# Layer normalization of each image piece issued in pairs of steps between VectorE's maxima, and the text's jobs moved to the end of their supertile

**Profiler page.** How to read it: one execution, slowest core, us unless ns; L and a number is a source line. 1 busy time by engine, 2 the same in 40 slices (tenths; PEclk the granted TensorE clock), 3 DMA queues, 4 the chain that set the end, 5 groups by cost and what they waited for, 6 DMA issues and landing times.

```text
span 9027.4 us, 202150 instructions
## 1 busy us (share of the span) xinstructions
PE 7736.8 (86%) x47971; PEld 3282.6 (36%) x47971; DVE 7662.2 (85%) x36497; ACT 5493.8 (61%) x13569; POOL 6400.9 (71%) x6660
## 2 busy tenths in 40 slices
PE   6888888888888889888788888888988888888873
PEld 3343333333333333333333333333433333333331
DVE  5888888888888888888788888888888888888873
ACT  2556666666566666666566666666666666666652
POOL 0367777777677777777767777777777777777777
PEclk8999999999999999999899999999999999999986
DMA  4243443445433433434633434433463333333332
GB/s 98 58 116 111 115 119 112 117 115 129 121 102 113 118 113 113 117 113 114 144 93 111 118 113 114 118 112 114 121 137 94 112 111 113 111 112 112 111 106 82
DMA packets 579094, 1009.39 MB, mean 112 GB/s; under 512 B 240313, under 2 KB 359036, under 8 KB 577660
## 3 DMA queue, kind: packets, MB, share of 16 engines
q0 software_dynamic: 315392, 856.06, 33.6%
q1 hardware_dynamic: 262396, 138.57, 6.2%
HBM read 948.35 MB, written 45.71 MB: 110 GB/s over the span
## 4 chain that ended last, share of the span: by engine, by line
PE 33%; DVE 29%; POOL 19%; issue 16%; SPq 1%; ACT 1%; DVEq 1%; DMA 1%; ACTq 0%; POOLq 0%
POOL gathered L786 19%; DVE mxp L1150 8%; PE bank L1530 7%; PE bank L1651 7%; PE bank L1681 5%; PE bank L1555 5%; DVE gathered L1086 4%; DVE shared L1282 3%; PE bank L1573 2%; DVE xd L1086 2%; PE bank L1609 2%; DVE shared L1277 2%; DVE p L1301 1%; DVE oneh L1318 1%; DVE picked L1320 1%
## 5 line engine op out<-in xcount | busy, mean ns | idle before, releaser
L786 POOL DMA_INDIRECT gathered<-in_table,idx x6656 | 6400.7, 962 | 2611.4 <-issue 2043.2
L914 ACT ACTIVATE probs<-bank 128x512 f32<-128x512 f32 x5408 | 3158.3, 592 | 2455.7 <-PE bank L1681 2348.1
L1150 DVE TENSOR_REDUCE mxp<-bank 128x1 f32<-128x512 f32 (+1 forms) x5824 | 3470.5, 636 | 523.2 <-PE bank L1555 448.8
L1555 PE MATMUL bank<-key_stack,query_stack 96*128 96x512 bf16 (+1 forms) x5824 | 2068.9, 375 | 922.4 <-DVE mxp L1150 810.8
L882 ACT ACTIVATE gathered<-gathered,gv 128x128 f32<-128x128 f32 x6656 | 2352.0, 392 | 175.6 <-DVE gv L1132 158.8
L1681 PE MATMUL bank<-query_stack,key_stack 128*128 128x256 bf16 x10816 | 2113.2, 281 | 73.7 <-issue 62.3
L1530 PE MATMUL bank<-gathered,idf 128*128 128x512 f32 x3328 | 1954.5, 673 | 178.8 <-ACT gathered L882 167.0
L1086 DVE CUSTOM_DVE_ANT_0 gathered<-x2c,gathered 128x128 f32<-128x128 f32 x6656 | 1820.5, 281 | 250.2 <-DMA gathered<-in_table,idx 244.7
L1651 PE MATMUL bank<-probs,values 128*32 128x256 f32 x21632 | 1921.1, 404 | 0.1
L1681 PEld LDWEIGHTS bank<-query_stack,key_stack 128*128 128x128 bf16 x10816 | 877.1, 102 | 1991.2 <-issue 1623.6
L1555 PEld LDWEIGHTS bank<-key_stack,query_stack 96*128 96x128 bf16 x5824 | 578.2, 99 | 1308.7 <-DVE mxp L1150 1084.6
(11 more groups left out here) (158 smaller groups left out, 4509.4 us busy)
## 6 DMA issues: line engine op xcount, KB each, us to landing
gathered<-in_table,idx POOLq DMA_INDIRECT x6656
piece_slab<-in_x SPq DMA_DIRECT2D x36, 560.0 KB, 4.2
query_stack<-q_parts SPq DMA_DIRECT2D x1248, 16.0 KB
key_stack<-key_cols SPq DMA_DIRECT2D x144, 84.0 KB
q_parts<-qparts SPq DMA_DIRECT2D x52, 192.0 KB
key_cols<-piece_parts SPq DMA_DIRECT2D x42, 168.0 KB
hres<-h_rows SPq DMA_DIRECT2D x52, 128.0 KB
out_rows<-ostage SPq DMA_DIRECT2D x104, 64.0 KB
```

The lines of the kernel that those rows point to most:

```text
L786: pool.indirect_dma_start(gat[0:rows, (j % RING) * PAIR + k, :], None, table, bass.IndirectOffsetOnAxis(ap=idx[a][0:rows, col:col + 1], ax ...
L914: act.activation(probs[:, n % 4, :], SCORES[n % 2][:, :], ACT.Exp, scale=E ** -0.5)\
L1150: dve.tensor_reduce(mxp[:, a, c:c + 1], ROWS[turn][:, 0:CW[c]], AX_X, ALU.max).then_inc(r_free, 1)
L1555: pe.matmul(ROWS[turn][:, 0:CW[c]], qst[0:SROWS, head, a * P:(a + 1) * P], kst[0:SROWS, head, c * CH:c * CH + CW[c]], start=True, stop=Tru ...
```

**Old kernel.**

- time, median of 3 runs (lowest to highest): 9037.77 us (9024.75 to 9042.33)
- profiled execution: its time, its span: 9029.68 us, 9027.4 us
- TensorE matmuls busy: 7736.8 us (86%)
- VectorE busy: 7662.2 us (85%)
- ScalarE busy: 5493.8 us (61%)
- GpSimd busy: 6400.9 us (71%)
- maxima, L1150: 3470.5 us, x5824, 636 ns each
- mean granted TensorE clock: 0.94 of full speed

**Reference program.**

```python
h = tok(x)                                   # shift, 1x1 conv to 256, 2x2 patches, linear to 128: 3136 tokens per image
h = concatenate([h, txt], axis=1)            # 128 text tokens more: 3264 per image, 4 images
n = layernorm(h)
h = h + attention(n)                         # 8 heads of 16, softmax over all 3264 keys
n = layernorm(h)
qh = n @ Wq.T + bq                           # per head two halves of 64
s, idx = top_k(einsum('nhcf,hcef->nhce', qh, keys), 8)
best_s, best_pos = top_k(s[:, :, 0, :, None] + s[:, :, 1, None, :], 8)
x = einsum('nd,nhkd->nhk', n, w_down[indices])            # rows gathered from a table of 16384
out = h + einsum('nhk,nhkd->nd', gelu(x) * softmax(best_s), w_up[indices])
```

**Patch.** The normalization of a piece is cut into 18 steps (statistics, their aggregation, 15 steps of the reciprocal square root, the scaling). Two are issued in each of the key steps 0 to 8 of the head in which the block stood at key step 3. Each step waits for the one before it just ahead of its own issue, no longer right behind it, and issues no dot in between; where another step calls `fill` and no dot is left, it may issue a norm step. The text's load, store, normalization and jobs move from heads 0 to 2 of supertile 0 (2 in the first image) to heads 5 to 7, behind the pieces; the text's load waits for the normalization before it instead of nothing but the stores.

```diff
--- before.py
+++ after.py
@@ -96,11 +96,12 @@
 NONE = {}
 START1 = {3: (("conv", "a"),), 4: (("rows", "a"),), 5: (("cols", "a"),), 6: (("keys", "a"),),
           7: (("values", "a", 0), ("values", "a", 1))}
-START2 = {0: (("conv", "a"), ("cols", "t")), 1: (("rows", "a"), ("keys", "t")), 2: (("values", "t", 0), ("cols", "a")),
-          3: (("keys", "a"), ("conv", "b")), 4: (("values", "a", 0), ("values", "a", 1), ("rows", "b")),
-          5: (("cols", "b"),), 6: (("keys", "b"),), 7: (("values", "b", 0), ("values", "b", 1))}
-FIRST = {0: (("conv", "a"), ("cols", "t")), 1: (("rows", "a"), ("keys", "t")), 2: (("values", "t", 0),), 3: (("cols", "a"),),
-         4: (("keys", "a"),), 7: (("values", "a", 0), ("values", "a", 1))}
+START2 = {0: (("conv", "a"),), 1: (("rows", "a"),), 2: (("cols", "a"), ("conv", "b")), 3: (("keys", "a"), ("rows", "b")),
+          4: (("values", "a", 0), ("values", "a", 1), ("cols", "b")), 5: (("keys", "b"),),
+          6: (("values", "b", 0), ("values", "b", 1), ("cols", "t")), 7: (("keys", "t"), ("values", "t", 0))}
+FIRST = {0: (("conv", "a"),), 1: (("rows", "a"),), 3: (("cols", "a"),), 4: (("keys", "a"),),
+         5: (("values", "a", 0), ("values", "a", 1)), 6: (("cols", "t"),), 7: (("keys", "t"), ("values", "t", 0))}
+TEXT_HEAD = 5
 ONE = {0: (("conv", "a"),), 1: (("rows", "a"),), 3: (("cols", "a"),), 4: (("keys", "a"),),
        7: (("values", "a", 0), ("values", "a", 1))}
 LAST = {0: (("conv", "a"),), 1: (("rows", "a"), ("conv", "b")), 2: (("cols", "a"), ("rows", "b")), 3: (("keys", "a"),),
@@ -110,7 +111,7 @@
 
 def slots(plan):
 
-    return [s for s in "tab" if any(job[1] == s for jobs in plan.values() for job in jobs)]
+    return [s for s in "abt" if any(job[1] == s for jobs in plan.values() for job in jobs)]
 
 
 def jobs_of(plan):
@@ -136,6 +137,7 @@
 GELU_C = 2.0 * 0.7978845608028654
 RSQRT_SEED = float(0x5F3759DF)
 GELU_DVE = 5
+RSQRT_STEPS = 3 + 3 * 4
 
 
 SETUP_DVE = 17
@@ -144,7 +146,8 @@
 NORM_DVE = 17
 NPART = len(KPART)
 PREP_DVE = 6
-UNIT_NORM = 17
+UNIT_NORM = 2 + RSQRT_STEPS
+NORM_BY = 8
 UNIT_SPLIT = 3
 SEL_DVE = 10
 PICK_DVE = 9
@@ -628,7 +631,9 @@
 
                 def load_text():
 
-                    sp.wait_ge(rows_stored, n * 16)
+                    sp.wait_ge(rows_stored, unit["t"] * 16)
+                    settled(sp)
+                    sp.wait_ge(unit_normed, unit["t"])
                     settled(sp)
                     sp.dma_start(prow[:, 0, :], txt[bass.ds(b + 1, 1), :, :].rearrange("b t d -> (b t) d")).then_inc(text_in, 16)
 
@@ -728,9 +733,6 @@
                             load_queries()
                         if plan is START1 or plan is FIRST:
                             load_piece(0)
-                        if "t" in unit:
-                            load_text()
-                            store_rows("t")
                         if not zero(g):
                             sp.wait_ge(h1_ready, g)
                             settled(sp)
@@ -740,6 +742,9 @@
                             for i in (H - 2, H - 1):
                                 load_values(g - 1, b, i, 0, LATE_FROM // P)
                                 load_late_values(g - 1, b, i)
+                    if "t" in unit and h == TEXT_HEAD:
+                        load_text()
+                        store_rows("t")
                     if ahead and h == 1:
                         store_queries(g + 1)
                     if ahead and h in (2, 4, 6):
@@ -954,7 +959,6 @@
             tn = Tally(NORM_DVE)
             tl = Tally(SEL_DVE)
             tk = Tally(PICK_DVE)
-            tun = Tally(UNIT_NORM)
             tus = Tally(UNIT_SPLIT)
 
             def setup():
@@ -1001,17 +1005,27 @@
                 step(dve.tensor_scalar(work, MISC[:, 0:Q], cols[:, 0:1], None, ALU.add))
                 split(work, qparts, Q, step).then_inc(qparts_ready, 1)
 
+            def rsqrt_step(n, k):
+
+                v, r, t = ln[:, 0, 0:n], ln[:, 3, 0:n], ln[:, 4, 0:n]
+                if k == 0:
+                    return dve.tensor_scalar(v, mv[:, 0:n, 1], EPS, None, ALU.add)
+                if k == 1:
+                    return dve.tensor_scalar(lnu[:, 0, 0:n], v.bitcast(U32), 1, None, ALU.logical_shift_right)
+                if k == 2:
+                    return dve.tensor_scalar(r.bitcast(U32), lnu[:, 0, 0:n], -1.0, RSQRT_SEED, ALU.mult, ALU.add)
+                if k % 4 == 3:
+                    return dve.tensor_tensor(t, v, r, ALU.mult)
+                if k % 4 == 0:
+                    return dve.tensor_tensor(t, t, r, ALU.mult)
+                if k % 4 == 1:
+                    return dve.tensor_scalar(t, t, -0.5, 1.5, ALU.mult, ALU.add)
+                return dve.tensor_tensor(r, r, t, ALU.mult)
+
             def rsqrt(n, step):
 
-                v, r, t = ln[:, 0, 0:n], ln[:, 3, 0:n], ln[:, 4, 0:n]
-                step(dve.tensor_scalar(v, mv[:, 0:n, 1], EPS, None, ALU.add))
-                step(dve.tensor_scalar(lnu[:, 0, 0:n], v.bitcast(U32), 1, None, ALU.logical_shift_right))
-                step(dve.tensor_scalar(r.bitcast(U32), lnu[:, 0, 0:n], -1.0, RSQRT_SEED, ALU.mult, ALU.add))
-                for _ in range(3):
-                    step(dve.tensor_tensor(t, v, r, ALU.mult))
-                    step(dve.tensor_tensor(t, t, r, ALU.mult))
-                    step(dve.tensor_scalar(t, t, -0.5, 1.5, ALU.mult, ALU.add))
-                    step(dve.tensor_tensor(r, r, t, ALU.mult))
+                for k in range(RSQRT_STEPS):
+                    step(rsqrt_step(n, k))
 
             def build(b):
                 tb.begin(b)
@@ -1055,6 +1069,7 @@
                 unit = {slot: n + i for i, slot in enumerate(slots(plan))}
                 norms = {at if kind == "cols" else at + 1: slot for at, todo in plan.items() for kind, slot, *_ in todo
                          if kind == "rows" or kind == "cols" and slot == "t"}
+                norming = [None, UNIT_NORM + 1]
                 if att:
                     ta.begin(g)
 
@@ -1100,6 +1115,8 @@
                     if k < PAIR:
                         dot(j, f, k)
                         dotting[2] = k + 1
+                    else:
+                        norm_on()
 
                 def gelu_step(f, k, ins):
                     ins.then_inc(gelu_dve, 1)
@@ -1161,39 +1178,42 @@
                     dve.scalar_tensor_tensor(out=mneg[:, :, 1], in0=mx[:, 0, :], scalar=-1.0, in1=mneg[:, :, 0],
                                              op0=ALU.mult, op1=ALU.subtract).then_inc(mneg_ready, 1)
 
-                def unstep(ins):
-                    ins.then_inc(unit_norm_dve, 1)
-                    fill()
-                    dve.wait_ge(unit_norm_dve, tun(ins))
-
                 def usstep(ins):
                     ins.then_inc(unit_split_dve, 1)
                     fill()
                     dve.wait_ge(unit_split_dve, tus(ins))
 
-                def norm_unit(slot):
-
-                    tun.begin(unit[slot])
-                    if slot == "t":
-                        dve.wait_ge(text_in, (b + 1) * 16)
-                        m, nt = P, 1
+                def norm_step(slot, k):
+
+                    m, nt = (P, 1) if slot == "t" else (PT, 2)
+                    if k == 0:
+                        if slot == "t":
+                            dve.wait_ge(text_in, (b + 1) * 16)
+                        else:
+                            dve.wait_ge(r_free, order.job("rows", slot)[0] + 1)
+                        settled(dve)
+                        for t in range(nt):
+                            last = dve.bn_stats(st[0:m, t, :], prow[0:m, t, :])
                     else:
-                        dve.wait_ge(r_free, order.job("rows", slot)[0] + 1)
-                        m, nt = PT, 2
-                    settled(dve)
-                    for t in range(nt):
-                        last = dve.bn_stats(st[0:m, t, :], prow[0:m, t, :])
-                    unstep(last)
-                    settled(dve)
-                    for t in range(nt):
-                        last = dve.bn_aggr(mv[0:m, t, :], st[0:m, t, :])
-                    unstep(last)
-                    rsqrt(nt, unstep)
-                    for t in range(nt):
-                        last = dve.tensor_scalar(pxrow[0:m, t, :], prow[0:m, t, :], mv[0:m, t, 0:1], ln[0:m, 3, t:t + 1],
-                                                 ALU.subtract, ALU.mult)
-                    last.then_inc(unit_normed, 1)
-                    tun.end()
+                        dve.wait_ge(unit_norm_dve, unit[slot] * UNIT_NORM + k)
+                        settled(dve)
+                    if k == 1:
+                        for t in range(nt):
+                            last = dve.bn_aggr(mv[0:m, t, :], st[0:m, t, :])
+                    elif 1 < k < UNIT_NORM:
+                        last = rsqrt_step(nt, k - 2)
+                    elif k == UNIT_NORM:
+                        for t in range(nt):
```

(17 more changed lines are left out.)

**After the run.** Run time went down by 1.1%.

The kernel takes 8937.15 us (median of 4 runs, 8927.66 to 8945.64) against 9033.38 us before on the same chip: a ratio of 0.9888, 95% interval 0.9876 to 0.9900. That is 1.12% faster: 101 us by the ratio, 96 us by the medians. The measured time lies inside the predicted range and 22 us from its middle.

The account below looks back on a forecast made before the run. The prediction took TensorE and VectorE to bound the kernel together, through three banks of scores. From 9037.8 us it took 105 for the pieces and 20 for the text, about 8913, and predicted 8915 us, range 8835 to 8995.

Parts of the forecast that it names:

- The block stops TensorE, and its clock falls: At a piece's normalization: TensorE sits idle for 5.66 us, then the granted clock is 0.50, its lower level (1.2 GHz).
- The three banks absorb it: In the score blocks: the norm, spread over nine key steps with no work removed, is absorbed by TensorE's three banks.
- 2.5 us for a piece, 105 us: Supertiles with a piece: normalization costs 5.4 us; about half, 2.5 us, is gained, 105 us over 42 pieces.
- steps no longer hidden behind dots: In the spread normalization: part of the saving is lost as dots issued inside the block return at their own cost; unsized.
- 20 us from the text: Text's load, waited for 32.1 us in two supertiles: 20 us gained with the clock's recovery, as convolution awaits the first piece's load.
- The way to the other side: VectorE's throughput sets the pace; unhidden waits add 1.5 us per piece, 63 us less the text's 20: 9080 us; slower 0.06.

**Why the prediction came out right, and which of its steps did not.**

**The main cause.** TensorE writes blocks of scores into three PSUM banks, and each is free again when VectorE has taken its maximum. The normalization of a piece as one block kept VectorE from its maxima for 5.6 us, at a place (key step 3 of 13) where TensorE had 1.4 us of work left before it needed a bank. TensorE then idled 5.7 us (the median of the 45 units), went on at a lower clock, and VectorE idled in its turn. Spreading the same steps over nine key steps, with the text already moved and without the extra semaphore increments (marks, for short), took the kernel from 9030.32 to 8896.94 us: 133 us by the medians, 139 by the ratios to the kernel before. The marks that the change puts in front of the steps cost 49 us of that, and the text's move brought 11. 139 - 49 + 11 = 101 us is the measured 1.12%; it must come out so, as all three are differences between the same four kernels, and by the intervals each is uncertain by some 10 to 20 us. A run outside this sum agrees with it: the change with the text left at its old place had a ratio of 0.9897 against the change's 0.9888, so the text's move brought 8 us there, within the noise.

**"The block stops TensorE, and its clock falls": right, but the clock is not where the gain lies.** The prediction read from the trace before that the block stopped TensorE for 5.66 us and that the clock was at its lower level (1.2 GHz) afterwards. In the trace after, the waits in this place are 0.70, 0.64 and 1.22 us, and the mean granted clock of the execution is 0.948 for 0.940. But TensorE's busy time stayed where it was (7736.8 us before, 7734.4 us after); the span lost idle time of TensorE alone. The Trainium skill, "TensorE: Matmul & The Clock Gate", section "HAM oscillation — how this bites in real kernels", describes waits between bursts of matmuls that throw the clock back each time. The trace agrees: with the text moved and the block left at key step 3, without the extra marks, the granted clock was 0.57 in the 4 us around TensorE's return after a wait of 5.78 us.

**"The three banks absorb it": only half the reason.** The prediction took short stops as such to be harmless. Two half blocks at key steps 0 and 3 brought 42 of the spreading's 139 us: over the whole execution TensorE idled 101 us less, and its work took 83 us more at a lower clock. One whole block at key step 6 brought 107 us, and in the regular supertiles (the 31 with one piece each) as much as the spreading. There TensorE had 5.20 us of its own work during the 5.60 us of the block. So the place counts for most of it. What the spreading does is keep every single stop short and move a part of VectorE's steps into the stretch behind, where the block at key step 6 found TensorE with work of its own: VectorE's load in the two stretches concerned went from 24.04 and 19.23 us to 20.95 and 21.86. That it is TensorE's own work that makes the place good is argued from the windows at key steps 3 and 6.

**2.5 us for a piece, 105 us: near by size, made of two terms.** The prediction took half of what a piece costs a supertile, 5.4 us, and counted 2.5 us of it, where half would be 2.7; that half was a guess between bounds. The 5.4 us themselves were too high: the twelve supertiles without a piece that they rest on include the last one, of 152.6 us; the other eleven take 161.7 us each, so that a piece costs 166.3 - 161.7 = 4.6 us. Measured in the regular supertiles, the spreading gave 3.07 us (166.25 to 163.18) and the marks took 0.73 back (163.18 to 163.91), so 2.3 us were left. Over the whole kernel that is 139 - 49 = 90 us for the predicted 105. The marks are the term that the sum lacked. The diff shows them, a semaphore increment ahead of each step instead of two in all; the prediction put the loss down to "steps no longer hidden behind dots". With all marks in place, a block without any dots ran as slowly as one with them (9119.21 against 9110.85 us), so the dots didn't make that block slow.

**20 us from the text: too much, in the right direction.** The move alone measured 11 us (ratio 0.9988, interval 0.9978 to 0.9997). The 32.1 us that VectorE waited for the text's load went, but TensorE's convolution now waits 20.4 us in two supertiles for the first piece's load, as the prediction said. With the block left, the two supertiles around the first change of image took 358.2 us before and 358.9 with the text moved, so nothing was gained there. Where the 11 us lie stays open: the profiled executions of the two kernels have nearly the same span (9027.4 and 9028.3 us).

**The way to the other side** that was named was VectorE's throughput, with waits between the steps that no dot hides. What was measured is the marks, 49 us against 139: without them two spread steps start 0.19 us apart, with them 0.31. What the waits cost by themselves, without marks, no run shows.

**What to carry to other kernels.**

When one engine does a long dependent chain between short jobs that another engine waits for, first ask at each place in the schedule how much work the other engine has until its next wait; a block put where that is nearly as long as the block (5.2 us of 5.6 here) gained as much in the regular supertiles as cutting it in pieces did. Cutting it in two at places where the other engine has little of its own (1.4 us at one, 1.8 us at the other) gained little, since most of what the waits lost in length came back as a lower clock. And count the semaphore instructions that a finer schedule adds to a dependent chain: here they took about a third of the gain.

**What the runs showed of the hardware that I had not expected.**

- A semaphore increment issued by itself between a wait and the next dependent small operation of VectorE moved its start by 0.115 us: starts 0.31 us apart in place of 0.195. With 16 more of such marks among its 18 steps, a block grew from 5.49 to 6.95 us; without them the spread form went from 8937.15 to 8896.94 us. The Trainium skill, "VectorE: DVE Perf Modes", section "Rules for kernel authors", advises for chained operations to "Minimize op *count*, not sems". For the increment that an operation carries itself, no run here says otherwise; for one that is an instruction of its own in the chain, the measurement decides against it.
- Beside such marks a dot (an independent 128x128 operation of VectorE) between two dependent steps is almost free: eleven of them made a block 6.95 us for 6.58, 0.03 us each. Without marks they cost more: steps with a dot between them start 0.28 us apart in the trace before, steps without one 0.195.
- A shorter wait of TensorE need not be a gain of the same size. With two waits per piece, the longest 3.0 us, in place of one of 5.8, the mean granted clock of the execution was 0.933 in place of 0.938; TensorE idled 101 us less, and its work took 83 us longer.
